# Splitting the diagonal score blocks at 64 columns in a fused attention and expert kernel

## The edit

The queries of a key block begin 64 later for all 128 keys (448, 320, 192 and 64 columns for a head). What is left of the diagonal block, the first 64 queries, needs only the first 64 keys: a square of 64 by 64. The squares of an even head lie on partitions 0 to 63 and those of an odd head on 64 to 127, in the same columns, so the 16 squares of a step fill 512 columns: 4608 for 5120. The values of the first 64 keys are copied to partitions 64 to 127 by one DMA for each sequence (v_low). Masks are eight selects of 2 x 64 columns and one product with a causal square over the 512 columns. Only the part v_low is new in the order.

```diff
-MASKS = 5
+MASKS = 9
+HALF = P // 2
+WIDE = [SEQ - P * i - HALF for i in range(T)]
+COLS = (SLOTS - 1) * SLOT + SLOT // 2
+def square_at(h, i):
+    return (SLOTS - 1) * SLOT + (h // 2) * T * HALF + i * HALF
...
+                sp.dma_start(v_low[b % 2][HALF:P, :, :, :, :].rearrange("p t u a d -> p (t u a d)"),
+                             v_aug[b % 2][0:HALF, :, :, :, :].rearrange("p t u a d -> p (t u a d)")).then_inc(v_low_in[b % 2], 16)
...
             def mask(b, g, unit):
...
+                for s in (0, 1) if unit == 0 else (2, 3):
+                    v = probs[g % 2][:, s * SLOT:(s + 1) * SLOT].rearrange("p (a c) -> p a c", a=2)
+                    for at in (0, WIDE[3 - s % 2]):
+                        part = v[:, :, at:at + HALF]
+                        nc.gpsimd.affine_select(out=part, in_=part, base=HALF, pattern=[[0, 2], [1, HALF]], **keep)\
+                            .then_inc(mask_done, 1)
+                if unit == 1:
+                    part = probs[g % 2][:, (SLOTS - 1) * SLOT:COLS].rearrange("p (x c) -> p x c", c=HALF)
+                    nc.gpsimd.tensor_mul(part, part, causal[:, :].unsqueeze(1).broadcast_to([P, 2 * T, HALF])).then_inc(mask_done, 1)
...
-                nc.scalar.activation(probs[g % 2][:, k * SLOT:(k + 1) * SLOT], ps_score[(SLOTS * g + k) % 2][:, :],
+                cols = min(SLOT, COLS - k * SLOT)
+                nc.scalar.activation(probs[g % 2][:, k * SLOT:k * SLOT + cols], ps_score[(SLOTS * n + k) % 2][:, 0:cols],
                                      ACT.Tanh, scale=1.0 / (CAP * HD ** 0.5)).then_inc(score_free, 1)
...
-                v = probs[g % 2][:, k0 * SLOT:k1 * SLOT]
+                v = probs[g % 2][:, k0 * SLOT:min(k1 * SLOT, COLS)]
...
+                for i in ((3, 0), (2, 1), (3, 0), (2, 1), range(T))[k]:
+                    for h in ((0, 1), (0, 1), (2, 3), (2, 3), range(REP))[k]:
+                        head, a = REP * g + h, h % 2
+                        rows = slice(ROWS * a, ROWS * a + ROWS)
+                        keys, queries = kT[par][rows, g % 2, i * P:(i + 1) * P], qT[par][rows, head // 2, :]
+                        if k < SLOTS - 1:
+                            at = PLACE[h, i] - k * SLOT
+                            last = nc.tensor.matmul(dst[:, at:at + WIDE[i]], keys, queries[:, i * P + HALF:SEQ], start=(at % 512 == 0),
+                                                    stop=True, skip_group_check=True)
+                        else:
+                            at = square_at(h, i) - k * SLOT
+                            last = nc.tensor.matmul(dst[HALF * a:HALF * a + HALF, at:at + HALF], keys[:, 0:HALF],
+                                                    queries[:, i * P:i * P + HALF], start=(at == 0), stop=True, skip_group_check=True)
...
+                        nc.tensor.matmul(ps_y[32 * h:32 * h + 32, i * P + HALF:SEQ], v_aug[b % 2][:, i, g % 2, h % 2, :],
+                                         probs[g % 2][:, at:at + WIDE[i]], start=(i == 0 and g % 2 == 0), stop=False,
+                                         skip_group_check=True)
+                for i in () if half == 0 else range(T):
+                    for h in range(REP):
+                        at, rows = square_at(h, i), slice(HALF * (h % 2), HALF * (h % 2) + HALF)
+                        values = (v_aug, v_low)[h % 2][b % 2]
+                        last = nc.tensor.matmul(ps_y[32 * h:32 * h + 32, i * P:i * P + HALF], values[rows, i, g % 2, h % 2, :],
+                                                probs[g % 2][rows, at:at + HALF], start=False, stop=(i == T - 1 and g % 2 == 1),
                                                 skip_group_check=True)
```

More of the change, by code:

```diff
@@ L63, in opening @@
     out = [("stats", 0), ("stats", 1), ("root", 0, 2), ("normalise_x", 0), ("x_norm", 0), ("x_norm", 1), ("stats", 2),
-           ("x_transpose", 0), ("stats", 3), ("qkv", 0, 0), ("qkv", 0, 1),
+           ("x_transpose", 0), ("stats", 3), ("qkv", 0, 0), ("qkv", 0, 1), ("v_low", 0),
            ("root", 2, 4)]
@@ L165, in make_order @@
             out.append(part)
+            if part[0] == "qk_rms" and part[2] == 0:
+                out.append(("v_low", part[1]))
     assert slots_done == NSLOT + LAG
@@ L169, in make_order @@
     return out
-ATTENTION = ("normalise_x", "scores", "y_transpose", "exp", "x_transpose", "pv", "qkv", "qk_rms", "y_tok", "split", "out_proj",
+ATTENTION = ("normalise_x", "scores", "v_low", "y_transpose", "exp", "x_transpose", "pv", "qkv", "qk_rms", "y_tok", "split", "out_proj",
              "k_transpose", "q_transpose")
@@ L177, with wide_slots @@
 USE = {part: n for n, part in enumerate(part for part in ORDER if part[0] in MISC)}
-def diag_slots():
+HALF = P // 2
+WIDE = [SEQ - P * i - HALF for i in range(T)]
+COLS = (SLOTS - 1) * SLOT + SLOT // 2
+def wide_slots():
     place = {}
[L183 to L190, removed]
-    return place
-PLACE = diag_slots()
+    for h in range(REP):
+        pair, a = h // 2, h % 2
+        for k, (first, second) in enumerate(((3, 0), (2, 1))):
+            at = (2 * pair + k) * SLOT + 512 * a
+            place[h, first] = at
+            place[h, second] = at + WIDE[first]
+    return place
+def square_at(h, i):
+    return (SLOTS - 1) * SLOT + (h // 2) * T * HALF + i * HALF
+PLACE = wide_slots()
 def build_program(nc, x, w_q, w_k, w_v, w_o, b1t, w1t, w2t, wrt, br, b2, gamma, beta, rope, out):
@@ L233, in build_program @@
         ident_b = sb("ident_b", [P, P], bf16)
+        causal = sb("causal", [P, P // 2])
         before = sb("before", [P, P], bf16)
@@ L257, in build_program @@
         v_aug = [sb(f"v_aug{i}", [P, T, 2, 2, 32]) for i in range(2)]
-        probs = [sb(f"probs{i}", [P, SLOTS * SLOT]) for i in range(2)]
+        v_low = [sb(f"v_low{i}", [P, T, 2, 2, 32]) for i in range(2)]
+        probs = [sb(f"probs{i}", [P, COLS]) for i in range(2)]
         y_raw = [sb(f"y_raw{i}", [P, SEQ]) for i in range(2)]
@@ L349, in build_program @@
         exp_done, mask_done = sem("exp_done"), sem("mask_done")
+        v_low_in = [sem(f"v_low_in{i}") for i in range(2)]
         pv_done, y_free = sem("pv_done"), sem("y_free")
@@ L442, in tables, with lower_values @@
                 sp.dma_start(both[:, :, F:F + D], b2.unsqueeze(0).broadcast_to([P, E, D])).then_inc(w2_b2_made, 16)
+            def lower_values(b):
+                for half in range(2):
+                    sp.wait_ge(*freed(("qkv", b, half)))
+                if b >= 2:
+                    sp.wait_ge(pv_done, (b - 1) * KV)
+                sp.dma_start(v_low[b % 2][HALF:P, :, :, :, :].rearrange("p t u a d -> p (t u a d)"),
+                             v_aug[b % 2][0:HALF, :, :, :, :].rearrange("p t u a d -> p (t u a d)")).then_inc(v_low_in[b % 2], 16)
             def load_rows(n):
@@ L518, in _ @@
                     tables()
+                elif part == "v_low":
+                    lower_values(a[0])
                 elif part == "picks":
@@ L541, in _ @@
                            base=PICKS * XT * P, channel_multiplier=ZERO_ROWS).then_inc(zero_made, 1)
-            pool.wait_ge(consts_made, 7)
+            nc.gpsimd.memset(causal[:, :], 1.0).then_inc(consts_made, 1)
+            pool.wait_ge(consts_made, 8)
             for i in range(2):
@@ L550, in _ @@
                                     pattern=[[1, P]], channel_multiplier=-1).then_inc(consts_made, 1)
-            pool.wait_ge(consts_made, 13)
+            keep = dict(compare_op=ALU.is_ge, fill=0.0, channel_multiplier=-1, pattern=[[1, HALF]])
+            nc.gpsimd.affine_select(out=causal[:, :], in_=causal[:, :], base=HALF, **keep).then_inc(consts_made, 1)
+            pool.wait_ge(consts_made, 15)
+            nc.gpsimd.affine_select(out=causal[0:HALF, :], in_=causal[0:HALF, :], base=0, **keep).then_inc(consts_made, 1)
             nc.gpsimd.tensor_copy(ident_b[:, :], ident[:, :]).then_inc(consts_made, 1)
@@ L567, in mask @@
                 pool.wait_ge(exp_done, (b * 4 + g) * 2 + (unit + 1))
[L568 to L578, removed]
+                keep = dict(compare_op=ALU.is_ge, fill=0.0, channel_multiplier=-1)
+                for s in (0, 1) if unit == 0 else (2, 3):
[7 more added lines that the diff above has]
+                    nc.gpsimd.tensor_mul(part, part, causal[:, :].unsqueeze(1).broadcast_to([P, 2 * T, HALF])).then_inc(mask_done, 1)
             def scatter(h, n):
@@ L682, in _ @@
         def _(pe):
-            pe.wait_ge(consts_made, 14)
+            pe.wait_ge(consts_made, 17)
             def scores(b, g, k):
@@ L711, in pv @@
                         pe.wait_ge(y_free, n // 2)
+                if half == 0 and g == 0:
+                    pe.wait_ge(v_low_in[b % 2], 16 * (b // 2 + 1))
                 for i in (0,) if half == 0 else range(1, T):
@@ L714, in pv @@
                         at = PLACE[h, i]
-                        last = nc.tensor.matmul(ps_y[32 * h:32 * h + 32, i * P:SEQ], v_aug[b % 2][:, i, g % 2, h % 2, :],
```

(14 more changed lines are left out.)

## What the kernel has to compute

```python
xn = layernorm(x)
q, k = rope(rms_norm(xn @ w_q)), rope(rms_norm(xn @ w_k))
v = xn @ w_v                                    # k, v: 4 heads, each used by 4 query heads
s = tanh(q @ k.T / sqrt(8) / 50) * 50
p = softmax(where(causal, s, -inf))
attn = (p @ v) @ w_o
logits = xn @ Wr.T + br                         # 8 experts, the best 2, softmax of the two
o = relu(xn @ W1[e].T + b1[e]) @ W2[e].T + b2[e]
out = x + attn + layer_norm(xn + sum(weight * o)) # gamma, beta
```

## Baseline

| | us |
|---|---|
| time, median of 3 (lowest to highest) | 925.62 (924.39 to 929.29) |
| the profiled execution: its own time | 924.08 |
| its span in the trace | 922.3 |
| TensorE busy | 757.1 (82%) |
| ScalarE busy | 758.1 (82%) |
| VectorE busy | 707.1 (77%) |
| GpSimd busy | 471.4 (51%) |

### Profiler output for the unedited kernel

The page is one execution under the profiler, slowest core; times in us unless marked ns, Lnnn a source line. Parts: engine busy times, 40 slices in busy tenths (PEclk is TensorE's granted clock), DMA queues, the critical chain, the costliest instruction groups (busy, mean ns, idle before and its releaser), DMA issues.

```text
span 922.3 us, 20705 instructions
## 1 busy us (share of the span) xinstructions
PE 757.1 (82%) x7024; PEld 523.0 (57%) x7024; DVE 707.1 (77%) x2067; ACT 758.1 (82%) x1068; POOL 471.4 (51%) x629
## 2 busy tenths in 40 slices
PE   2565689887878879998998999989999898885753
PEld 2422356665655557776676766667777666663221
DVE  6699978968467567777977789695867879879596
ACT  2297868869789769898897999989999888887890
POOL 1038842458888864443565657564543534434220
PEclk9558789999999989999999999999999999998795
DMA  6991143446556466555666757665766767650221
GB/s 169 352 305 55 41 124 90 130 113 181 137 164 173 133 187 177 154 162 158 184 196 189 211 162 224 200 192 171 205 194 194 216 179 225 181 162 10 60 78 46
DMA packets 110520, 149.51 MB, mean 162 GB/s; under 512 B 15744, under 2 KB 60928, under 8 KB 110416
## 3 DMA queue, kind: packets, MB, share of 16 engines
q1 hardware_dynamic: 101552, 129.95, 49.8%
q0 software_dynamic: 8864, 18.24, 5.6%
HBM read 115.68 MB, written 37.19 MB: 166 GB/s over the span
## 4 chain that ended last, share of the span: by engine, by line
PE 35%; DVE 29%; POOL 12%; ACT 12%; issue 7%; DMA 3%; SPq 2%; DVEq 0%
PE ps_y L715 7%; POOL rows_in L599 7%; PE ps_hid L848 7%; PE ps_misc L836 6%; ACT probs L626 5%; ACT probs L634 4%; PE ps_score L700 4%; POOL probs L576 3%; ACT hT L660 3%; PE ps_misc L723 3%; PE ps_misc L775 2%; POOL rows_out L607 2%; DVE xn_half L1219 2%; PE ps_misc L830 2%; DVE xn_half L1224 2%
## 5 line engine op out<-in xcount | busy, mean ns | idle before, releaser
L626 ACT ACTIVATE probs<-ps_score 128x1024 f32<-128x1024 f32 x320 | 324.1, 1061 | 57.1 <-PE ps_score L700 57.0
L576 POOL TENSOR_SCALAR_AFFINE_SELECT probs<-probs 128x512 f32<-128x512 f32 (+1 forms) x320 | 181.0, 590 | 247.1 <-ACT probs L634 246.5
L634 ACT ACTIVATE probs<-probs 128x2048 f32<-128x2048 f32 (+1 forms) x128 | 303.4, 2370 | 2.0
L660 ACT ACTIVATE hT<-ps_hid,w_t 128x128 f32<-128x128 f32 x596 | 173.9, 401 | 63.1 <-PE ps_hid L848 62.7
L607 POOL DMA_INDIRECT rows_out<-o_row,xs x149 | 153.1, 1027 | 125.8 <-DVE o_row L1175 102.3
L715 PE MATMUL ps_y<-probs,v_aug 128*32 128x512 f32 (+3 forms) x2048 | 182.4, 478 | 27.5 <-POOL probs L576 27.5
L848 PE MATMUL ps_hid<-xsT,w_t 128*128 128x128 f32 x1192 | 163.7, 282 | 11.1 <-DMA w_t<-w_b 8.4
L836 PE MATMUL ps_misc<-w_t,hT 128*128 128x128 f32 x1192 | 161.7, 280 | 3.6 <-DVE y_tok L1064 2.2
L848 PEld LDWEIGHTS ps_hid<-xsT,w_t 128*128 128x128 f32 x1192 | 150.0, 197 | 13.2 <-DMA w_t<-w_b 9.0
L836 PEld LDWEIGHTS ps_misc<-w_t,hT 128*128 128x128 f32 x1192 | 154.6, 201 | 4.9 <-DVE y_tok L1064 2.5
L700 PE MATMUL ps_score<-qT,kT 64*128 64x512 bf16 (+3 forms) x1024 | 118.8, 316 | 39.4 <-ACT probs L626 35.9
(11 more groups left out here) (125 smaller groups left out, 868.1 us busy)
## 6 DMA issues: line engine op xcount, KB each, us to landing
w_t<-w_b SPq DMA_DIRECT2D x149, 320.0 KB
w_t<-w_b SPq DMA_DIRECT2D x149, 258.0 KB, 3.1
rows_in<-w_t SPq DMA_DIRECT2D x38, 258.0 KB, 4.3
xs<-rows_in SPq DMA_DIRECT2D x149, 64.5 KB, 2.9
space<-rows_out SPq DMA_DIRECT2D x16, 512.0 KB, 4.5
x_res<-in_x SPq DMA_DIRECT2D x16, 256.0 KB, 3.9
out<-xn_half SPq DMA_DIRECT2D x16, 256.0 KB, 2.5
rows_out<-o_row,xs POOLq DMA_INDIRECT x149
```

The source lines that it names most:

```text
L576: nc.gpsimd.affine_select(out=part, in_=part, compare_op=ALU.is_ge, fill=0.0, base=0, pattern=[[0, n] for n in part.shape[1:-1]] + [[1, P] ...
L626: nc.scalar.activation(probs[g % 2][:, k * SLOT:(k + 1) * SLOT], ps_score[(SLOTS * g + k) % 2][:, :], ACT.Tanh, scale=1.0 / (CAP * HD ** 0 ...
L634: nc.scalar.activation(v, v, ACT.Exp, scale=CAP).then_inc(exp_done, 1)
L660: last = nc.scalar.activation(hT[m % T_RING][:, c * P:(c + 1) * P], ps_hid[:, c * P:(c + 1) * P], ACT.Relu, bias=w1_t[m % W_RING][:, F + c ...
```

## Expected

TensorE's order was taken to set the pace beside expert tiles, ScalarE and VectorE elsewhere. +22 us TensorE, 8 back in waits, about -10 without tiles, perhaps +3 masks: together +7 us; predicted 931 us, range 902 to 952.

## On the chip

Change in run time: +1.2%.

| | before | changed |
|---|---|---|
| time, median of 4 (lowest to highest), us | 927.45 (924.39 to 932.24) | 938.43 (934.7 to 944.44) |
| the profiled execution: its time, and its span | 924.08, 922.3 | 937.14, 935.4 |
| ratio of the times, with its 95% interval | | 1.0117 (1.0081 to 1.0153) |

The account below looks back on a forecast made before the run.

Parts of the forecast that it names:

- TensorE's division: Score and value products cut into more pieces: 0.5 us more TensorE a step (0.2 to 0.9), +22 us over 45 steps.
- the longer mask: GpSimd's eight selects and one product, 3.4 us for 2.96: 0.45 us a step, perhaps +3 us where it also scatters rows.
- ScalarE's 52 us: 512 columns fewer in tanh and exp save about 0.81 us a step, 52 us of ScalarE's 758 over 64 steps.
- waits that vanish: In some 45 steps with expert tiles, some 8 us of the +22 come back from waits on ScalarE.
- steps without expert tiles: Some 15 steps at the start and the end, paced by ScalarE and VectorE: about -10 us.
- the copy of the values: The small copy of the values has steps of slack and should cost nothing.
- The way to the other side: Squares cost TensorE nothing, both wait for ScalarE, about 35 steps keep 0.81 us: 897 us; faster by over 0.5%: chance 0.35.

Follow-up runs that it names:

- ScalarE's part alone: Kernel before, from the third step on with the fifth tanh at 512 columns and the second exponential at 2560 (4608 for 5120): 917.82 us, 0.9886.

## Review

### Why the forecast held, and which of its terms failed

The main cause of the measured 1.2% is one new instruction on GpSimd: the product of 512 columns with the causal square, once in each of the 64 steps. With a select over the same columns in its place (which leaves the squares' mask out) the changed kernel takes 913.6 us, 0.9855 of the kernel before; with the product 938.43, 1.0117. The nine new mask instructions alone, put into the kernel before, make it 1.0134, and 0.9855 with a select in place of the product there too.

- *Forecast: slower, 931 us within 902 to 952.* Measured 938.43. Direction and range held, but that the sum came out near is luck: its terms were wrong both ways. (They add up to 925.6 + 7 = 933, not to 931.)
- *Forecast: TensorE's division costs 0.5 us a step, +22 us over 45 steps, the largest term.* This is the step that failed. The traces have 0.16 us a step (value products 2.73 to 2.86 us, score products 1.81 to 1.84), and the changed kernel with the old masks stands at 0.9962 against 0.9886 for ScalarE's part alone: 0.76%, 7 us, which is also 45 times 0.16. The forecast let every piece of 64 columns cost over half of one of 128. A piece that stands alone does (37 ns for 51), but the squares' value products on the two halves of the rows run side by side, 32.62 us together where each half fills 32.3, and so fill 21 ns each.
- *Forecast: the longer mask costs 0.45 us a step, and +3 us in all.* The second failed step, and too small both in size and in reach. The masks grew from 2.83 to 3.64 us, 0.81 us a step, since the product took 1267 ns where the forecast had put its floor, 0.68 us, as its size. And putting the old masks back into the changed kernel brings it to 923.85 us: the masks cost 14.4 us (1.55%), not 3. The reach is seen in the traces: the changed kernel is 12.27 us late by the 24th of the 64 steps, and in the 39 steps after that needs 520.41 us for 521.17. Up to there GpSimd's own list of scatters and masks is most of the chain (62% of it from 172 to 341 us of the kernel before), which the forecast had not looked for.
- *What the forecast lacked: masks on GpSimd hold up VectorE, the product most.* VectorE was 29% of the chain that ended last in the kernel before, and the sum has no term for its hold-ups. With two selects as long as the product in its place (3.75 us of masks a step for 3.64) the kernel took 926.72 us, 0.9955. So of the product's 2.6% some 1.0 (0.9855 to 0.9955) is its length in GpSimd's list and 1.6 (0.9955 to 1.0117) is that it is a product. The split is rough: by the spans of the three profiled executions (910.9, 926.1 and 935.4 us) the length has 15.2 of 24.5 us. Up to the 24th step the kernels with the product and with two selects are 11.4 and 13.1 us later than with one: the length. After that the product alone costs 10.6 us (520.41 for 509.78 us from the 24th to the 63rd step). VectorE was busy for 714.1 us with it and 689.1 without. Against the kernel before, whose five wide selects hold VectorE up too (707.1 us), the product costs nothing in those later steps; it takes back what the short selects would have gained.
- *Forecast: ScalarE's 52 us give back some 18, in waits that vanish and in steps without expert tiles.* Its shorter work alone, in the kernel before, gave 10.6 us of 50. That ScalarE doesn't set the pace held; its wait for the hidden products rose from 36.2 to 64.8 us. In the order ScalarE alone, TensorE's division, masks, the parts are -10.6, +7 and +14.4 us; they add up to the measured 1.2% because the last two are differences along that order.
- *Forecast: the copy of the values costs nothing.* Held: 0.9953 without it, 0.9962 with it, both with the old masks.
- *The way to the other side: 897 us, if the squares cost TensorE nothing and ScalarE sets the pace.* The squares cost little, but ScalarE's part alone came to 917.82 us only.

Left open: how much of the gain of nine short selects over five wide ones (0.9855 with the nine alone in the kernel before) is their width. The traces show shorter hold-ups: VectorE's sum of the expert rows takes 295 ns on average where no mask runs beside it, 490 where it meets one of the five wide selects (40 of 149 sums), and 383 where it meets only short ones (31 sums with the nine selects); VectorE is busy for 28.3 us less. But the nine selects also cover fewer columns, 1536 for 2048, and no run parts the two. That VectorE carries the product's 10.6 us is likewise read from its busy time and not isolated. Whether the rest of the change gains less beside short selects is not shown either: 0.9962 with the old masks and no gain beside the nine, within these intervals, may be the same.

### What to carry to other kernels

When an engine off the bottleneck gets a new kind of instruction, look for its measured duration with that kind of operands, and ask whom it holds up: here one two-operand product on GpSimd, with its share of 2.6%, outweighed the 1.1% that ScalarE's shorter work gave. An engine that is half busy on average (51%) may be the chain in some steps; find those in the chain of waits before calling a lengthening small. And the masks weighed as much as the score area: nine short selects alone took 1.45% off and ScalarE's shorter work 1.14%, the same within their intervals. These runs price the masks and are no kernels to keep, since their selects don't make the causal mask.

### What the runs showed of the hardware

A VectorE sum of two operands in SBUF nearly stands still beside GpSimd's product: in the changed kernel the 18 sums of the expert rows that meet one take 1014 ns on average, the 95 that meet no mask 295. The timeline of one (start, duration in us):

```profile
546.34 1.26 POOL L605 TENSOR_TENSOR probs<-probs,causal 128x512 f32<-128x512 f32 x1
546.46 1.28 DVE L1217 TENSOR_TENSOR o_row<-o_row,xs 128x128 f32<-128x128 f32 x1
```

Begun 0.12 us after the product, it ends at 547.74, 0.14 us after it. The same sum takes 348 ns on average in the kernel before and 411 here, by the two pages:

```profile
L1175 DVE TENSOR_TENSOR o_row<-o_row,xs 128x128 f32<-128x128 f32 x149 | 51.8, 348 | 5.1
```

```profile
L1217 DVE TENSOR_TENSOR o_row<-o_row,xs 128x128 f32<-128x128 f32 x149 | 61.2, 411 | 5.2
```

The Trainium skill, page "SBUF — State Buffer", section "SBUF: two separate sides", says that VectorE and GpSimd share one pair of ports, locked by whoever starts first for a whole instruction, where a VectorE operation reads two inputs from SBUF and GpSimd's reads SBUF too. The two ends 0.14 us apart agree roughly: a sum that had waited for the whole product would have ended some 0.29 us after it, and starts and ends on GpSimd are rough.

GpSimd's product over 512 columns took 1272 ns over the whole span, a select over the same columns 690: 1.84 times. The Trainium skill, page "GPSIMD Engine Reference", section "4.1 Engine selection", puts two-input operations at about half of VectorE's speed and one-input ones near line rate; 1.84 times for a second input fits that, while no run here has the same product on VectorE.

Also new was that 64-column products on TensorE, packed into halves of the rows and groups of columns, cost only 0.16 us a step (4.54 to 4.70 us of score and value products) for 48 more instructions.
